# A causal convolution over two blocks of rows: what it hands on is formed by VectorE in PSUM, not copied out by ScalarE

## The chip, the cores and the metric

The kernel runs on the 8 cores of one Trainium2 chip, each with its own rows of the input; nothing passes between cores. The time is the device time of the slowest core, in microseconds (us). TensorE is called PE here, VectorE DVE, ScalarE ACT, GpSimd POOL, as in the profile.

## The reference

One layer: a gated linear attention (a delta rule over 1024 rows and 32 value heads of width 128), then a layer norm, an expert layer (8 experts, the best 2 of each row), and a layer norm. The change touches the step between the projection and the attention, a causal convolution of 4 taps along the rows, for each channel by itself:

```python
mixed = hidden_states @ W_qkv
x = jnp.transpose(mixed, (0, 2, 1))
x = jnp.pad(x, ((0, 0), (0, 0), (KCONV - 1, 0)))
y = jax.lax.conv_general_dilated(x, conv_w[:, None, :], (1,), 'VALID', feature_group_count=CONV_DIM, ...)
mixed = _silu(jnp.transpose(y, (0, 2, 1)))
q, k, v = jnp.split(mixed, [KEY_DIM, 2 * KEY_DIM], axis=-1)
...
    S = S * jnp.exp(gt)[..., None, None]
    kv_mem = jnp.einsum('bhk,bhkv->bhv', kt, S)
    delta = (vt - kv_mem) * bt[..., None]
    S = S + kt[..., None] * delta[:, :, None, :]
    o = jnp.einsum('bhk,bhkv->bhv', qt, S)
```

## The kernel before

A core owns 512 of the 1024 rows of one batch entry (its own rows, `OWN`) and goes through the 512 rows ahead of them too (`PRE`), for the state that they leave. The loop is over 16 key heads; each head has the two kinds in turn, and g = 2 x head + kind counts them. For each g there are four projections of 128 channels: j = 0 the key, 1 the query, 2 and 3 the two values. PE writes one into a PSUM bank of 512 columns, a column a row. The query of the rows ahead is not needed, but its last three columns are, so PE makes 4 columns of it.

The convolution of projection j (steps named `A_p0` to `A_p3`) is done by two engines. ACT copies the bank, times the newest tap's weight, to `conv` (L1178), and signals `conv_started`. DVE adds the three older taps in place (L1390), each a multiply and add of the bank shifted by 1, 2 or 3 columns: 128x511, 128x510 and 128x509. The first columns of the own rows need the last three columns of the rows ahead. For these ACT copies, with the rows ahead, the bank's last three columns to `tail` (L1182), and with the own rows DVE adds from `tail` what reaches over the border: 128x1, 128x2 and 128x3, between the wide taps. Each tap waits for the one whose columns it adds to, by a semaphore.

Behind it: ACT's tanh (`A_s`, L1191), DVE's gate (`A_s`, L1401), PE's transpose (`A_t`, L934). The rest of a head, in names: `B_kk` DVE's scaled key products (L1425), from which POOL sets a diagonal (L1629) and forms the inverse of pairs (L1637), which PE transposes in `B_t2` (L986); `B_q0` to `B_x5` the doubling of that inverse; `L_` the chunks of the rows ahead and `F_` those of the own rows, one after another through the state: `ks` state times key and the residual (L1473), `w0`, `bw`, `cw` and `sw` further products and their corrections on DVE (L1488, L1497, L1515); `O_qm` the outputs (L1527), `O_out` the output projection (L1553).

What each engine does, and in what sequence, is written out by hand: `ORDER` for the regular rounds (3 to 14, 12 of them), `FIRST` for rounds 0 to 2, `LAST` for round 15 and the drain, one table for each engine. `A_p3/1:1` there is step A_p3 with the own rows of the round before. Every engine works its table off in order and waits where a semaphore isn't there yet. The banks are handed out in the order of PE's table, three to the `A_` steps and two to `L_`, `F_` and `O_`; before PE writes a bank it waits for the reader of what was in it, so `L_ks0` waits for DVE's `O_qm0`, and `F_sw0` for DVE's `L_ks1`.

## Time and profile before

| | us |
|---|---|
| time, median of 3 runs | 1142.85 (1141.75 to 1143.03) |
| profiled execution, span of the slowest core | 1141.1 |
| spans of the 8 cores in it | 1134.1 to 1141.1 |
| PE busy | 1100.0 (96%) |
| DVE busy | 882.5 (77%) |
| ACT busy | 878.5 (77%) |
| POOL busy | 629.8 (55%) |

The rows further down are of one profiled execution, of its slowest core, core 5; its own time is given only as the span, which is 1.75 us under the median of the runs. The first 30 us prepare tables, the attention runs to about 950 us, the expert layer after that; in the steady stretch from 200 to 800 us the granted clock of PE is 1.00. In a row in order of time stand the start and the length in us, the engine (PEld is PE's load of weights, which a product begins with), the line, the operation, what it writes and reads, its columns, and how often it follows on itself; in brackets the idle time of the engine ahead of it and what ended it. Two operations on an engine overlap at their ends, so the distance from start to start is what one costs the queue, and the length is what a waiting engine sees.

### The profile page before, as it was taken

To read this page: it belongs to the slowest core of one execution; us is meant where nothing else is said; L and a number is where in the kernel's file an instruction comes from. 1 tells how busy PE (TensorE), PEld (TensorE's weight loads), DVE (VectorE), ACT (ScalarE), POOL (GpSimd) and SP (SyncE) were. 2 spreads that over 40 slices of the span, in tenths; PEclk is the share of its full clock that TensorE was granted. 3 is DMA by queue.
4 is the path that set the end of the run, shared out by engine and by line. 5 is a ranking of instruction groups with operands and counts; after the bars stand their busy time and mean duration, and the time that the engine had idled before them with its cause. 6 is when DMAs were issued, how large, how long until landed. Compare 5 with 4: busy or idle time off the path is not lost. (4 is left out here: it accounts for less than half of the span.)

```text
span 1141.1 us, 30124 instructions; the slowest of 8 cores (1134.1 to 1141.1 us)
## 1 busy us (share of the span) xinstructions
PE 1100.0 (96%) x10633; PEld 977.6 (86%) x10633; DVE 882.5 (77%) x1957; ACT 878.5 (77%) x2369; POOL 629.8 (55%) x695
## 2 busy tenths in 40 slices
...
DMA packets 38561, 33.10 MB, mean 29 GB/s; under 512 B 5264, under 2 KB 34192, under 8 KB 38416
## 3 DMA queue, kind: packets, MB, share of 16 engines
...
HBM read 30.65 MB, written 0.52 MB: 27 GB/s over the span
## 5 line engine op out<-in xcount | busy, mean ns | idle before, releaser
L1390 DVE SCALAR_TENSOR_TENSOR at_conv<-bank,conv_w,at_conv 128x511 f32<-128x511 f32 x336 | 250.0, 744 | 5.0 <-ACT at_tail L1182 1.6
L660 PE MATMUL bank<-x_s,w_s 128*128 128x512 f32 (+1 forms) x768 | 197.0, 390 | 0.9 <-PEq L328 0.9
L660 PEld LDWEIGHTS bank<-x_s,w_s 128*128 128x128 f32 x768 | 131.9, 190 | 22.0 <-issue 1.1
L1614 POOL TENSOR_SCALAR_AFFINE_SELECT at_spread<-tab_g 128x1024 fp32r<-128x1024 f32 x64 | 76.1, 1188 | 61.3 <-PE bank L962 47.5
L1452 DVE TENSOR_TENSOR at_x_l<-bank,level_mask 128x512 f16<-128x512 f32 x128 | 88.0, 687 | 26.0 <-PE bank L1001 25.1
L1045 PE MATMUL bank<-at_resid_r,at_inv_t 128*128 128x128 f32 x512 | 104.7, 290 | 3.2 <-ACT at_resid_r L1301 1.6
L1271 ACT ACTIVATE at_inv<-bank 128x512 f16<-128x512 f32 x160 | 97.5, 610 | 11.7 <-PE bank L1019 9.6
L1629 POOL TENSOR_SCALAR_AFFINE_SELECT at_b_t<-at_b_t 128x1024 f32<-128x1024 f32 x32 | 40.0, 1251 | 117.3 <-DVE at_b_t L1425 117.3
L1653 POOL TENSOR_TENSOR at_k_dec<-at_k_tok,at_last_decay 128x256 f32<-128x256 f32 x112 | 68.4, 613 | 65.4 <-PE bank L1045 65.2
L1276 ACT ACTIVATE at_inv_h<-bank 128x512 f16<-128x512 f32 x160 | 97.6, 610 | 0.0
L1178 ACT ACTIVATE at_conv<-bank,conv_w 128x512 f32<-128x512 f32 x112 | 79.1, 706 | 19.8 <-PE bank L660 14.1
L1045 PEld LDWEIGHTS bank<-at_resid_r,at_inv_t 128*128 128x128 f32 x512 | 81.2, 190 | 13.1 <-DVE at_resid_r L1488 4.6
L1045 PE MATMUL bank<-at_w_val,at_b_t 128*128 128x128 f32 x512 | 81.4, 286 | 2.4 <-DVE at_o_tok L1527 1.5
L1001 PEld LDWEIGHTS bank<-at_inv,at_b_h 128*128 128x128 f16 x1536 | 62.5, 98 | 23.9 <-issue 9.9
L1401 DVE SCALAR_TENSOR_TENSOR at_silu<-at_silu,at_conv 128x512 f32<-128x512 f32 x112 | 79.9, 724 | 2.5 <-ACT at_silu L1191 2.4
L1013 PE MATMUL bank<-at_inv_h,at_x_l 128*128 128x64 f16 x1536 | 77.7, 193 | 3.0 <-DVE at_x_l L1452 2.6
L1497 DVE TENSOR_TENSOR at_w_val<-at_w_val,bank 128x256 f32<-128x256 f32 x128 | 53.5, 418 | 34.4 <-PE bank L1045 32.0
L1001 PE MATMUL bank<-at_inv,at_b_h 128*128 128x64 f16 x1536 | 77.4, 193 | 2.0 <-ACT at_inv L1262 1.2
L1637 POOL TENSOR_TENSOR at_inv_h<-at_b_t,pair_mask 128x1024 f16<-128x1024 f32 x32 | 77.5, 2423 | 2.5
L1788 PE MATMUL bank<-moe_xT,moe_w_s 128*128 128x512 f32 x336 | 77.7, 390 | 0.1
L1249 ACT ACTIVATE at_decay<-bank,tab_b 128x128 f32<-128x128 f32 x256 | 75.1, 409 | 2.6 <-PE bank L962 2.3
L1045 PE MATMUL bank<-at_w_val,at_k_dec 128*128 128x128 f32 x448 | 74.7, 289 | 2.4 <-DVE at_w_val L1497 0.8
(200 smaller groups left out, 3100.3 us busy)
## 6 DMA issues: line engine op xcount, KB each, us to landing
...
```

Source lines behind the costliest of these rows:

```text
L660: last = nc.tensor.matmul(out, w_s[:, a, kt, j * P:(j + 1) * P], x_s[:, b, kt, cols], start=(n == 0), stop=(n == KT * 3 - 1))
L1001: last = mm(bank_b[0][:, u * P // 2:(u + 1) * P // 2], b_h[:, g % 2, u, :], even_blocks(inv[:, g % 2, u, :], s), start=True, stop=True)
L1013: last = mm(bank_b[1][:, u * P // 2:(u + 1) * P // 2], x_l[l][:, u, :], odd_blocks(inv_h[:, g % 2, u, :], s), start=True, stop=True)
L1045: last = mm(c_bank(name, on)[:, h * P:(h + 1) * P], lhs_of(on, h), rhs[:, on.kind, h, :], start=True, stop=True)
L1178: last = copy(conv[:, j % 2], bank[:], ACT.Copy, scale=conv_w[:, g // KINDS, tap:tap + 1])
L1271: copy(even_blocks(inv[:, g % 2], s), bank_b[0][:].rearrange(shaped, u=UNITS, s=s), ACT.Copy).then_inc(inv_ready[l].sem, 1)
L1276: copy(odd_blocks(new, s), bank_b[1][:].rearrange(shaped, u=UNITS, s=s), ACT.Copy).then_inc(inv_t_ready[l].sem, 1)
L1390: tap = nc.vector.scalar_tensor_tensor(rows, ahead, weight, rows, ALU.mult, ALU.add)
L1401: nc.vector.scalar_tensor_tensor(silu[:, j % 2], silu[:, j % 2], 1.0, conv[:, j % 2], ALU.add, ALU.mult).then_inc(silu_done[j], 1)
L1452: nc.vector.tensor_tensor(even_blocks(x_l[l][:], s), bank_b[0][:].rearrange("p (u k s) -> p u k s", u=UNITS, s=s), mask.to_broadcast([P, U ...
L1637: nc.gpsimd.tensor_tensor(inv_h[:, g % 2], b_t[:, g % SLOTS], consts["pair_mask"][:].unsqueeze(1).to_broadcast([P, UNITS, P]), ALU.mult).t ...
L1788: last = mm(psum[2 * (m % 2) + w][:], w_of(e, a, w, kt)[:, m * P:(m + 1) * P], xT[:, x, kt, :], start=(n == 0), stop=(n == 3 * KT - 1))
```

## The change

`tail` becomes `carry`: not the last three columns themselves, but what they add to the first three of the next rows, already weighted and summed. DVE forms it from the bank in three steps (`carry_step`): the oldest weight times the last three columns, plus the next weight times the last two, plus the third times the last. With the own rows a single operation then writes the first three columns of `conv`: newest weight times the bank, plus `carry`.

ACT loses its 64 tail copies, 4 a head, and with them its part of the step for the query of the rows ahead, which DVE now does alone; PE's bank is given back by DVE's new semaphore `query_carried`. DVE's small operations go from 12 a head to 16: with the own rows 4 instead of 12, with the rows ahead 12 instead of none. In the tables `A_p1` of the rows ahead leaves ACT's order and enters DVE's, in regular rounds like this:

```diff
 "scalar":
-        A_p3/1:1 B_x4/0:1 A_b0/1:1 B_q5/0:1 A_p1/0:0 O_qm1/1:1 L_rr0/0:0 B_x5/0:1 A_s2/1:1 W_3/1:1 L_w00/0:0 F_rr0/0:0
+        A_p3/1:1 B_x4/0:1 A_b0/1:1 B_q5/0:1 O_qm1/1:1 L_rr0/0:0 B_x5/0:1 A_s2/1:1 W_3/1:1 L_w00/0:0 F_rr0/0:0 F_w00/0:0
 "vector":
-        L_sw1/1:1 A_p3/1:1 O_qm1/1:1 F_ks0/0:0 B_kk/1:1 A_s2/1:1 L_bw0/0:0 L_cw0/0:0 F_bw0/0:0 L_sw0/0:0 F_cw0/0:0
+        L_sw1/1:1 A_p3/1:1 A_p1/0:0 O_qm1/1:1 F_ks0/0:0 B_kk/1:1 A_s2/1:1 L_bw0/0:0 L_cw0/0:0 F_bw0/0:0 L_sw0/0:0
```

The same three times in `FIRST` and once in `LAST`; the tables of PE and POOL are as they were. The code:

```diff
                 if j == QUERY and on % KINDS == PRE:
-                    return conv_started[j], on + 1
+                    return query_carried, on // KINDS + 1
...
@@ -1167,20 +1166,11 @@
 
                 def emit(g):
                     wait(act, proj_done[j], g + 1)
-                    bank = a_bank(name, g)
-                    newest = bank[:, COLS - TAIL:]
-                    if j == QUERY and g % KINDS == PRE:
-                        newest = bank[:, 1:TAPS]
-                    else:
-                        before, count = same_place_before(j, g)
-                        wait(act, silu_done[before], count)
-                        tap = (j + 1) * TAPS - 1
-                        last = copy(conv[:, j % 2], bank[:], ACT.Copy, scale=conv_w[:, g // KINDS, tap:tap + 1])
-                    if g % KINDS == PRE:
-
-                        wait(act, conv_done[j], counted(j, g - 1))
-                        last = copy(tail[:, j, :], newest, ACT.Copy)
-                    last.then_inc(conv_started[j], 1)
+                    before, count = same_place_before(j, g)
+                    wait(act, silu_done[before], count)
+                    tap = (j + 1) * TAPS - 1
+                    copy(conv[:, j % 2], a_bank(name, g)[:], ACT.Copy,
+                         scale=conv_w[:, g // KINDS, tap:tap + 1]).then_inc(conv_started[j], 1)
                 return emit
 
             def tanh_conv(j):
@@ -1368,31 +1358,67 @@
         @block.vector
         def _(dve):
             taps = 0
+            carried = [0] * PROJ
 
             def convolve(j):
 
                 def emit(g):
                     nonlocal taps
-                    if j == QUERY and g % KINDS == PRE:
+                    out, bank = conv[:, j % 2], a_bank(f"A_p{j}", g)
+                    only_carry = j == QUERY and g % KINDS == PRE
+
+                    def weight(k):
+                        return conv_w[:, g // KINDS, j * TAPS + k:j * TAPS + k + 1]
+
+                    last = bank[:, 1:TAPS] if only_carry else bank[:, COLS - TAIL:]
+
+                    def carry_step(k):
+                        rows = carry[:, j, 0:TAIL - k]
+                        if k == 0:
+                            return nc.vector.tensor_scalar(rows, last, weight(0), None, ALU.mult)
+                        wait(dve, tap_done, carried[j])
+                        return nc.vector.scalar_tensor_tensor(rows, last[:, k:], weight(k), rows, ALU.mult, ALU.add)
+
+                    if only_carry:
+                        wait(dve, proj_done[j], g + 1)
+                        for k in range(TAIL):
+                            step = carry_step(k)
+                            if k < TAIL - 1:
+                                step.then_inc(tap_done, 1)
+                                taps += 1
+                                carried[j] = taps
+                        step.then_inc(query_carried, 1)
                         return
-                    out, bank = conv[:, j % 2], a_bank(f"A_p{j}", g)
-                    wait(dve, conv_started[j], g + 1)
-                    pieces = 2 if g % KINDS == OWN else 1
+                    wait(dve, conv_started[j], counted(j, g))
+                    if g % KINDS == OWN:
+                        if j == QUERY:
+                            wait(dve, query_carried, g // KINDS + 1)
+                        else:
+                            wait(dve, tap_done, carried[j])
+                        nc.vector.scalar_tensor_tensor(out[:, 0:TAIL], bank[:, 0:TAIL], weight(TAIL), carry[:, j, :],
+                                                       ALU.mult, ALU.add).then_inc(tap_done, 1)
+                        taps += 1
+                    tapped = taps
                     for k in reversed(range(TAIL)):
                         back = TAIL - k
-                        weight = conv_w[:, g // KINDS, j * TAPS + k:j * TAPS + k + 1]
-                        for piece in range(pieces):
-                            if back > 1:
-
-                                wait(dve, tap_done, taps - pieces + 1)
-                            rows = out[:, back:] if piece == 0 else out[:, 0:back]
-                            ahead = bank[:, 0:COLS - back] if piece == 0 else tail[:, j, TAIL - back:]
-                            tap = nc.vector.scalar_tensor_tensor(rows, ahead, weight, rows, ALU.mult, ALU.add)
-                            if back < TAIL or piece < pieces - 1:
-                                tap.then_inc(tap_done, 1)
+                        if back > 1 or g % KINDS == OWN:
+                            wait(dve, tap_done, tapped)
+                        if back == TAIL and g % KINDS == PRE:
+                            carry_step(back - 1).then_inc(tap_done, 1)
+                            taps += 1
+                            carried[j] = taps
+                        tap = nc.vector.scalar_tensor_tensor(out[:, back:], bank[:, 0:COLS - back], weight(k),
+                                                             out[:, back:], ALU.mult, ALU.add)
+                        if back < TAIL:
+                            tap.then_inc(tap_done, 1)
+                            taps += 1
+                            tapped = taps
+                            if g % KINDS == PRE:
+                                carry_step(back - 1).then_inc(tap_done, 1)
                                 taps += 1
-                            else:
-                                tap.then_inc(conv_done[j], 1)
+                                carried[j] = taps
+                        else:
+                            tap.then_inc(conv_done[j], 1)
                 return emit
 
             def gate(j):
```

DVE's order of instructions, before, in a regular round, from A_p3 with the own rows to A_s2 with the same rows (bank2 holds the projection, bank7 the outputs):

```order
L1390 SCALAR_TENSOR_TENSOR at_conv<-bank2,conv_w,at_conv 128x511
L1390 SCALAR_TENSOR_TENSOR at_conv<-at_tail,conv_w,at_conv 128x1
L1390 SCALAR_TENSOR_TENSOR at_conv<-bank2,conv_w,at_conv 128x510
L1390 SCALAR_TENSOR_TENSOR at_conv<-at_tail,conv_w,at_conv 128x2
L1390 SCALAR_TENSOR_TENSOR at_conv<-bank2,conv_w,at_conv 128x509
L1390 SCALAR_TENSOR_TENSOR at_conv<-at_tail,conv_w,at_conv 128x3
L1527 SCALAR_TENSOR_TENSOR at_o_tok<-bank7,tab_c,at_o_tok 128x128 x2
L1473 SCALAR_TENSOR_TENSOR at_resid<-bank6,tab_c,at_v_tok 128x128 x2
L1425 TENSOR_TENSOR at_b_t<-bank5,at_decay 128x1024
L1401 SCALAR_TENSOR_TENSOR at_silu<-at_silu,at_conv 128x512
```

The same place in the changed kernel:

```order
L1398 SCALAR_TENSOR_TENSOR at_conv<-bank2,conv_w,at_carry 128x3
L1410 SCALAR_TENSOR_TENSOR at_conv<-bank2,conv_w,at_conv 128x511
L1410 SCALAR_TENSOR_TENSOR at_conv<-bank2,conv_w,at_conv 128x510
L1410 SCALAR_TENSOR_TENSOR at_conv<-bank2,conv_w,at_conv 128x509
L1378 TENSOR_SCALAR at_carry<-bank1,conv_w 128x3
L1380 SCALAR_TENSOR_TENSOR at_carry<-bank1,conv_w,at_carry 128x2
L1380 SCALAR_TENSOR_TENSOR at_carry<-bank1,conv_w,at_carry 128x1
L1553 SCALAR_TENSOR_TENSOR at_o_tok<-bank7,tab_c,at_o_tok 128x128 x2
L1499 SCALAR_TENSOR_TENSOR at_resid<-bank6,tab_c,at_v_tok 128x128 x2
L1451 TENSOR_TENSOR at_b_t<-bank5,at_decay 128x1024
L1427 SCALAR_TENSOR_TENSOR at_silu<-at_silu,at_conv 128x512
```

The small taps are gone from between and behind the wide ones, one operation that reads `at_carry` stands ahead of them, and the query's three carry steps stand between the convolution and the outputs.

DVE's order at the key's convolution with the rows ahead (A_p0), from F_cw0 to the residual of L_ks1, before:

```order
L1497 TENSOR_TENSOR at_w_val<-at_w_val,bank7 128x256
L1390 SCALAR_TENSOR_TENSOR at_conv<-bank2,conv_w,at_conv 128x511
L1390 SCALAR_TENSOR_TENSOR at_conv<-bank2,conv_w,at_conv 128x510
L1390 SCALAR_TENSOR_TENSOR at_conv<-bank2,conv_w,at_conv 128x509
L1473 SCALAR_TENSOR_TENSOR at_resid<-bank6,tab_c,at_v_tok 128x128 x2
```

The same place in the changed kernel:

```order
L1523 TENSOR_TENSOR at_w_val<-at_w_val,bank7 128x256
L1410 SCALAR_TENSOR_TENSOR at_conv<-bank2,conv_w,at_conv 128x511
L1378 TENSOR_SCALAR at_carry<-bank2,conv_w 128x3
L1410 SCALAR_TENSOR_TENSOR at_conv<-bank2,conv_w,at_conv 128x510
L1380 SCALAR_TENSOR_TENSOR at_carry<-bank2,conv_w,at_carry 128x2
L1380 SCALAR_TENSOR_TENSOR at_carry<-bank2,conv_w,at_carry 128x1
L1410 SCALAR_TENSOR_TENSOR at_conv<-bank2,conv_w,at_conv 128x509
L1499 SCALAR_TENSOR_TENSOR at_resid<-bank6,tab_c,at_v_tok 128x128 x2
```

One carry step has come between the first two wide taps, and two between the second and the third. The convolutions of the two values with the rows ahead change in the same way.

## Rows read from the trace of the kernel before

**Rows 1.** The page's first line and its table of engines
```profile
span 1141.1 us, 30124 instructions; the slowest of 8 cores (1134.1 to 1141.1 us)
...
PE 1100.0 (96%) x10633; PEld 977.6 (86%) x10633; DVE 882.5 (77%) x1957; ACT 878.5 (77%) x2369; POOL 629.8 (55%) x695
```

**Rows 2.** Busy us (x instructions) of each engine, 300 to 820 us
```profile
300.00:820.00 520.00, 517.57 (x5506) 465.65 (x5505) 458.57 (x1028) 470.20 (x1322) 305.24 (x352) 1.00 0.07 21
```

**Rows 3.** Order of time; PE's weight loads of B_t2: start us, us long
```profile
461.15 0.59 PEld L986 LDWEIGHTS bank<-ident_h,at_inv_h 128*128 128x128 f16 x8
...
517.24 0.59 PEld L986 LDWEIGHTS bank<-ident_h,at_inv_h 128*128 128x128 f16 x8
...
573.02 0.58 PEld L986 LDWEIGHTS bank<-ident_h,at_inv_h 128*128 128x128 f16 x8
```

**Rows 4.** Order of time, DVE: first value's convolution, own rows
```profile
561.27 0.75 DVE L1390 SCALAR_TENSOR_TENSOR at_conv<-bank,conv_w,at_conv 128x511 f32<-128x511 f32 x1
561.93 0.21 DVE L1390 SCALAR_TENSOR_TENSOR at_conv<-at_tail,conv_w,at_conv 128x1 f32<-128x1 f32 x1
562.06 0.74 DVE L1390 SCALAR_TENSOR_TENSOR at_conv<-bank,conv_w,at_conv 128x510 f32<-128x510 f32 x1
...
563.63 0.60 DVE L1515 SCALAR_TENSOR_TENSOR at_state<-at_state,tab_c,bank 128x128 f32<-128x128 f32 x2
```

**Rows 5.** The same, DVE: key's convolution, rows ahead, and its successor
```profile
572.76 2.31 DVE L1390 SCALAR_TENSOR_TENSOR at_conv<-bank,conv_w,at_conv 128x511 f32<-128x511 f32 x3
574.99 0.60 DVE L1473 SCALAR_TENSOR_TENSOR at_resid<-bank,tab_c,at_v_tok 128x128 f32<-128x128 f32 x2
```

**Rows 6.** The same, DVE: two small operations, the second dependent
```profile
30.65 0.18 DVE L614 TENSOR_SCALAR pre_a_log<-pre_a_log 128x32 f32<-128x32 f32 x1
30.87 0.42 DVE L615 TENSOR_TENSOR pre_g_all<-pre_g_all,pre_a_log 128x256 f32<-128x256 f32 x1
```

**Rows 7.** The same, ACT: a tail copy and its successor
```profile
516.30 0.16 ACT L1182 ACTIVATE at_tail<-bank 128x3 f32<-128x3 f32 x1
516.35 0.60 ACT L1228 ACTIVATE at_v_tok<-bank 128x512 f32<-128x512 f32 x1
```

**Rows 8.** The same, 563 to 573 us: PE's weight loads, DVE, GpSimd
```profile
563.99 0.75 PEld L660 LDWEIGHTS bank<-x_s,w_s 128*128 128x128 f32 x6
...
569.73 0.42 PEld L934 LDWEIGHTS bank<-ident,at_silu 128*128 128x128 f32 x4
570.33 0.30 PEld L1045 LDWEIGHTS bank<-at_resid_r,at_inv_t 128*128 128x128 f32 x2 [0.18 <-DVE at_resid_r L1488]
...
566.38 0.21 DVE L1390 SCALAR_TENSOR_TENSOR at_conv<-at_tail,conv_w,at_conv 128x3 f32<-128x3 f32 x1
566.69 0.61 DVE L1527 SCALAR_TENSOR_TENSOR at_o_tok<-bank,tab_c,at_o_tok 128x128 f32<-128x128 f32 x2
...
568.88 0.68 DVE L1401 SCALAR_TENSOR_TENSOR at_silu<-at_silu,at_conv 128x512 f32<-128x512 f32 x1
...
570.60 2.37 POOL L1637 TENSOR_TENSOR at_inv_h<-at_b_t,pair_mask 128x1024 f16<-128x1024 f32 x1
```

**Rows 9.** The same: PE's weight load of F_sw0
```profile
575.71 0.52 PEld L1045 LDWEIGHTS bank<-at_w_val,at_k_dec 128*128 128x128 f32 x4
```

**Rows 10.** The same, 586 to 589 us: DVE, and PE's load of L_ks0
```profile
586.15 2.31 DVE L1390 SCALAR_TENSOR_TENSOR at_conv<-bank,conv_w,at_conv 128x511 f32<-128x511 f32 x3
588.37 0.60 DVE L1527 SCALAR_TENSOR_TENSOR at_o_tok<-bank,tab_c,at_o_tok 128x128 f32<-128x128 f32 x2
...
589.09 0.30 PEld L1034 LDWEIGHTS bank<-at_state,at_kT 128*128 128x128 f32 x2 [0.21 <-issue]
```

**Rows 11.** The same, two heads earlier: DVE, and PE's load of L_ks0
```profile
474.29 2.31 DVE L1390 SCALAR_TENSOR_TENSOR at_conv<-bank,conv_w,at_conv 128x511 f32<-128x511 f32 x3
476.81 0.61 DVE L1527 SCALAR_TENSOR_TENSOR at_o_tok<-bank,tab_c,at_o_tok 128x128 f32<-128x128 f32 x2 [0.22 <-issue]
...
477.54 0.30 PEld L1034 LDWEIGHTS bank<-at_state,at_kT 128*128 128x128 f32 x2 [0.52 <-issue]
```

More of the change, by code:

```diff
@@ new lines @@
+        A_p0/3 L_rr0/3 B_x3/1 L_w00/3 B_q4/1 A_t2/2 A_s0/3 A_t3/2 B_x4/1 B_round/2 A_p1/3 D_0/3 A_t0/3 B_q5/1 B_t2/2
+        L_rr1/3 A_p2/3 B_x5/1 W_3/3 B_x0/2 A_b0/3 A_s1/3 L_w01/3 W_1/3 B_x1/2 A_p3/3 D_1/3 B_x2/2 A_s2/3 A_t1/3 B_x3/2
+        B_q4/2 W_2/3 B_x4/2 L_rr0/4 B_q5/2 A_s3/3 F_rr0/4 B_x5/2 F_w00/4 L_w00/4 B_round/3 A_p0/4 A_t2/3 B_t2/3 A_b1/3
+        A_s0/4 A_p2/4 L_rr1/4 F_rr1/4 L_w01/4 O_qm0/4 B_x0/3 A_s2/4 A_t0/4 F_w01/4 B_x1/3 D_0/4 A_b0/4 A_p3/4 B_x2/3
+        D_1/4 O_qm1/4 L_rr0/5 A_p0/5 A_s3/4 L_w00/5 B_x3/3 A_t3/3 B_q4/3 A_t2/4 A_s0/5 A_z/4 B_round/4 F_rr0/5 B_x4/3
@@ L148 @@
         L_ks1/2 B_qk/1 A_p2/2 L_bw1/2 B_q1/1 A_p3/2 L_cw1/2 A_n0/2 B_q2/1 L_sw1/2 A_s3/2 A_s2/2 B_q3/1 L_ks0/3 A_p0/3
-        B_kk/2 L_bw0/3 A_s0/3 L_cw0/3 L_sw0/3 A_p1/3 L_ks1/3 A_n0/3 B_q0/2 A_p2/3 B_q1/2 A_s1/3 B_q2/2 A_p3/3 B_q3/2
-        L_bw1/3 L_cw1/3 A_s2/3 A_n1/3 L_ks0/4 L_sw1/3 B_kk/3 F_ks0/4 A_s3/3 F_bw0/4 L_bw0/4 F_cw0/4 L_cw0/4 A_p0/4
-        L_sw0/4 F_sw0/4 A_s0/4 L_ks1/4 F_ks1/4 B_q0/3 A_p2/4 O_qm0/4 B_qk/3 B_q1/3 L_bw1/4 A_s2/4 L_cw1/4 F_bw1/4
-        A_n0/4 L_sw1/4 B_q2/3 F_cw1/4 L_ks0/5 A_p3/4 O_qm1/4 B_q3/3 A_p0/5 B_kk/4 L_bw0/5 F_sw1/4 A_s3/4 F_ks0/5
@@ L153 @@
-        L_cw0/5 A_z/4 L_sw0/5 A_s0/5 F_bw0/5 L_ks1/5 B_q0/4 F_cw0/5 A_p1/5 B_q1/4 F_sw0/5 A_s1/5 F_ks1/5 A_z/5
+        A_p1/2 B_kk/2 L_bw0/3 A_s0/3 L_cw0/3 L_sw0/3 A_p1/3 L_ks1/3 A_n0/3 B_q0/2 A_p2/3 B_q1/2 A_s1/3 B_q2/2 A_p3/3
+        B_q3/2 L_bw1/3 L_cw1/3 A_s2/3 A_n1/3 L_ks0/4 L_sw1/3 B_kk/3 F_ks0/4 A_s3/3 F_bw0/4 L_bw0/4 F_cw0/4 L_cw0/4
+        A_p0/4 L_sw0/4 F_sw0/4 A_s0/4 L_ks1/4 F_ks1/4 B_q0/3 A_p2/4 O_qm0/4 A_p1/4 B_qk/3 B_q1/3 L_bw1/4 A_s2/4 L_cw1/4
+        F_bw1/4 A_n0/4 L_sw1/4 B_q2/3 F_cw1/4 L_ks0/5 A_p3/4 O_qm1/4 B_q3/3 A_p0/5 B_kk/4 L_bw0/5 F_sw1/4 A_s3/4
@@ L154 @@
+        F_ks0/5 L_cw0/5 A_z/4 L_sw0/5 A_s0/5 F_bw0/5 L_ks1/5 B_q0/4 F_cw0/5 A_p1/5 B_q1/4 F_sw0/5 A_s1/5 F_ks1/5 A_z/5
     """),
@@ L193 @@
-        O_qm0/1 F_w01/1 B_x5/-1 A_z/1 A_t2/-1 O_qm1/1 F_rr0/2 F_w00/2 O_sq/1 A_z/2 O_gt/1 F_rr1/2 O_qm0/2 F_w01/2
-        O_qm1/2 F_rr0/3 F_w00/3 A_z/3 O_sq/2 O_gt/2 F_rr1/3 O_qm0/3 F_w01/3 O_qm1/3 O_sq/3 O_gt/3
+        B_q4/-4 A_p3/-3 B_x4/-4 B_q5/-4 A_s2/-3 B_x5/-4 F_rr0/-2 O_qm1/-3 W_3/-3 L_w00/-2 A_p0/-2 A_b1/-3 F_w00/-2
+        A_s3/-3 B_round/-3 B_t2/-3 A_s0/-2 A_t2/-3 A_t3/-3 A_p2/-2 L_rr1/-2 O_sq/-3 B_x0/-3 L_w01/-2 W_z/-3 F_rr1/-2
+        A_t0/-2 B_x1/-3 O_gt/-3 D_0/-2 O_qm0/-2 L_rr0/-1 A_s2/-2 F_w01/-2 A_p3/-2 B_x2/-3 L_w00/-1 A_b0/-2 D_1/-2
@@ new lines @@
+        A_p0/-1 A_s3/-2 B_x3/-3 B_q4/-3 A_s0/-1 A_z/-2 F_rr0/-1 B_x4/-3 O_qm1/-2 A_t2/-2 B_round/-2 A_p1/-1 B_q5/-3
+        F_w00/-1 B_t2/-2 B_x5/-3 L_rr1/-1 O_sq/-2 L_w01/-1 B_x0/-2 A_t0/-1 A_t3/-2 A_s1/-1 D_0/-1 B_x1/-2 F_rr1/-1
+        O_gt/-2 O_qm0/-1 A_z/-1 F_w01/-1 B_x2/-2 A_t1/-1 A_p2/-1 B_x3/-2 L_rr0/0 B_q4/-2 A_b0/-1 A_p3/-1 D_1/-1 F_rr0/0
+        B_x4/-2 B_q5/-2 O_qm1/-1 B_x5/-2 A_b1/-1 L_w00/0 A_s3/-1 F_w00/0 A_s2/-1 B_round/-1 O_sq/-1 B_t2/-1 L_rr1/0
+        L_w01/0 W_z/-1 B_x0/-1 O_gt/-1 B_x1/-1 F_rr1/0 O_qm0/0 F_w01/0 A_z/0 L_rr0/1 L_w00/1 B_x2/-1 A_t3/-1 F_rr0/1
@@ L195 @@
+        O_qm1/0 B_x3/-1 F_w00/1 B_q4/-1 O_sq/0 L_rr1/1 W_z/1 L_w01/1 B_x4/-1 B_q5/-1 F_rr1/1 O_gt/0 O_qm0/1 F_w01/1
+        B_x5/-1 A_z/1 A_t2/-1 O_qm1/1 F_rr0/2 F_w00/2 O_sq/1 A_z/2 O_gt/1 F_rr1/2 O_qm0/2 F_w01/2 O_qm1/2 F_rr0/3
+        F_w00/3 A_z/3 O_sq/2 O_gt/2 F_rr1/3 O_qm0/3 F_w01/3 O_qm1/3 O_sq/3 O_gt/3
     """),
     "vector": places("""
-        L_bw1/-3 B_q2/-4 A_n0/-3 L_ks0/-2 O_qm0/-3 L_cw1/-3 B_q3/-4 L_sw1/-3 A_n1/-3 F_bw1/-3 F_ks0/-2 F_cw1/-3
-        A_p2/-3 A_p3/-3 B_kk/-3 A_s2/-3 O_qm1/-3 L_bw0/-2 A_p0/-2 L_cw0/-2 A_s3/-3 L_sw0/-2 F_bw0/-2 F_cw0/-2 L_ks1/-2
+        L_bw1/-3 B_q2/-4 A_n0/-3 L_ks0/-2 O_qm0/-3 L_cw1/-3 B_q3/-4 L_sw1/-3 A_n1/-3 F_bw1/-3 F_ks0/-2 F_cw1/-3 A_p2/-3
```

68 lines of the change are left out of this document (27 added, 41 removed).

## The prediction

> **What bounds the kernel now.** Three views, in this order. First the page's table of engines [rows 1]: TensorE (PE) shows 96% of the span, DVE and ScalarE (ACT) 77% each. The shares mix the steady stretch with the start and the expert layer behind it, so second the busy time of a window in the steady stretch [rows 2]: of 520 us PE is busy 517.57, its weight loads 465.65, ACT 470.20, DVE 458.57. That looks like a kernel that only TensorE bounds, with 61 us of DVE idleness to put new work into. But PE's busy time is modelled and overlaps, and all four engines run orders written out by hand, so the question is at which places PE's next row starts right behind a row of DVE. Third, therefore, the rows of one head in order of time, engine by engine. A head repeats in 55.78 us (the weight loads of B_t2 start at 517.24 and 573.02, [rows 3]).
>
> Three places have PE at DVE's heels. (a) A_t2 loads at 569.73, 0.17 us behind the end of A_s2's gate (568.88 + 0.68); and B_kk, in the same DVE run, feeds GpSimd, whose pair inverse ends at 570.60 + 2.37 = 572.97, and B_t2 loads at 573.02 [rows 3, 8]. (b) DVE's L_ks1 ends at 574.99 + 0.60 = 575.59, and PE's F_sw0, which takes the bank that L_ks1 read, loads at 575.71 [rows 5, 9]. (c) DVE's O_qm0 ends at 588.37 + 0.60 = 588.97, and L_ks0, in the bank that O_qm0 read, loads at 589.09 [rows 10]. In each DVE ran without a gap for some microseconds, and a convolution lies in that run.
>
> One accident in the trace tests (c). At 476.81 the DVE stood for 0.22 us at "issue", after a convolution that began at 474.29: 2.52 us from start to start, where the same pair two heads later takes 2.22 (586.15 to 588.37). PE's L_ks0 came at 477.54, only 0.12 us behind the late O_qm0's end, and B_t2 of that head came 56.09 us after the one before (461.15 to 517.24), where 55.78 is regular [rows 3, 10, 11]. So 0.3 us lost on DVE at this place became 0.3 us of the program, and nothing gave it back.
>
> **The change, part by part.**
>
> *ScalarE.* Per head four tail copies go (64 in all), 0.16 us each, but they start 0.05 us before their successor [rows 7]: what goes is about 0.05 us of ACT's queue each, 0.2 us a head, and DVE's start signal comes some 0.05 us sooner. At the three places above it is not ACT's signal that DVE waits for. I take nothing; if ACT were what PE waits for, and all 0.16 counted, it would be 4 x 0.16 = 0.64 a head (a rival).
>
> *DVE, own rows (4 projections a head).* Before, six taps, three wide and three small: 561.27 to 563.63 = 2.36 us. The small one lies between two wide ones, each start to start 0.66 and then 0.13 (561.27, 561.93, 562.06) [rows 4]. Without small ones, three wide taps that wait for each other take 572.76 to 574.99 = 2.23 [rows 5]. So three small taps of 0.21 us cost 0.13 together: they fill the wait of the next wide tap for the one before, which is (2.31 - 0.74)/2 = 0.78 from start to start; the last wide one gives way after 0.66. After, one small operation comes first and the wide tap behind it waits for its end: 0.21 + 0.04, the 0.04 from two dependent small operations elsewhere (0.18 long, 0.22 apart) [rows 6]. Sum 0.25 + 0.78 + 0.78 + 0.66 = 2.47: +0.11.
>
> *DVE, rows ahead (key and two values).* Before 2.23. After: wide, carry, wide (0.79, the carry is hidden), then 0.66 to the second carry, which the third must wait for, 0.25, then 0.13 and the last wide 0.66: 2.49, so +0.26, call it +0.27 with the extra waits.
>
> *DVE, the query's rows ahead.* New on DVE: three carry steps in a chain, 0.25 + 0.25 + 0.13 = 0.63, placed between A_p3 and O_qm1. Its projection loads from 563.99, 0.75 us long, while DVE is in A_p3 until 566.5, so it waits for nothing there [rows 8]. The next user of its bank, A_b1, comes some 8 us later.
>
> The trace has no carry step that reads the bank. Bounds: as cheap as the small taps behind a wide one, 0.13 each (query 0.39, rows ahead +0.14, own rows 0), or every one exposed at 0.25 (query 0.75, rows ahead +0.50). I take the chain above, because its waits are those of rows that I have; the tail's taps are the same operation with the same number of columns.
>
> Here a rule can be weighed. Six taps against three [rows 4, 5] cost 0.13 us. By the Trainium skill, "VectorE: DVE Perf Modes", The DRAIN you can't avoid, an operation's flush cannot be skipped and one should minimise the count of operations, not the waits; then three small taps would cost 0.63 us, and the trace disagrees here.
>
> *What it is worth.* Place (a): two own convolutions and the query's chain, 0.11 x 2 + 0.63 = 0.85, less the 0.18 us for which DVE stood ahead of O_qm1 (566.38 + 0.13 to 566.69) [rows 8] = 0.67. Behind it wait B_kk, GpSimd's two steps and B_t2: 0.67 late, with 0.05 to spare. A_t2 is late by about 0.62, and at PE's next wait on DVE, L_cw0 at 570.33, its 0.18 idleness takes part of it [rows 8]: 0.45 is left. Place (b) adds the key's 0.27 to that 0.45: 0.72, which covers the 0.67. Place (c): two value convolutions, 0.54, in full. Together 1.26 us a head. The own convolutions of key and query (+0.11 each) lie in runs behind which DVE waits for PE or ACT 0.4 to 1 us, and I cost them at nothing; without that cover 0.2 a head.
>
> The tables have 12 regular rounds: 12 x 1.26 = 15.1. Rounds 1, 2 and 15 are ordered otherwise, and I take half, 1.9 (13.5 rounds' worth in all). The first head, where ACT did the query's tail ahead of the key's copy, wins about what it loses: 0. Sum 17.0. Against the profiled span of 1141.1 [rows 1] that is 1158.1; the median of the runs is 1.75 above that span, so 1159.8, of which I take 1159, since small covers that I haven't seen only shrink it. By the bounds: cheap carries give 0.39 - 0.18 = 0.21 at (a), 0.14 more at (b), 0.28 at (c), 0.6 a head, 8 in all: 1151; all exposed gives 0.8, 0.5 and 1.0, less 0.2, 2.1 a head: 1168.
>
> **The rivals.**
> - *Only (c) counts.* (a) and (b) rest on my reading of order; only (c) has the accident behind it. Against it: 0.05 to 0.17 us of spare room [rows 3, 8, 9]. 0.54 x 13.5 = 7.3: 1150.
> - *No change.* DVE is idle 61 of 520 us, 6.6 a head, and gets 1.9 more a head (4 x 0.11 + 3 x 0.27 + 0.63); it moves into the gaps. Against it the accident [rows 11]. 1143. The Trainium skill's "Perfetto Trace Analysis", Identifying the Most-Contended Engine, would have one look at TensorE alone; by that the change is worth nothing.
> - *Faster.* ACT is what PE waits for: it is busier than DVE in the steady stretch, and each tail copy held its queue in front of a store that feeds PE. It decides if the places at DVE's heels are in truth at ACT's, and DVE's 1.9 us find gaps. 0.64 x 15 = 9.6 less: 1133. Against it: the copies overlap their successors, 0.05 us each [rows 7], which makes this 3 us at best, 1140.
> - *Every operation counts in full*, the rule above as a mechanism: 0.21 us for each added and removed small operation. Place (a) has two own convolutions with two small operations fewer each, -0.84 + 0.63, no delay; (b) gets 0.63, (c) 1.26: 1.9 a head, times 13.5 is 26: 1169. The six taps' 2.36 us speak against it [rows 4].
>
> **How the numbers follow.** A measurement of this kernel tells about 0.2%, 2.3 us, from no change. Chances: the forecast with its sizes (1154 to 1166) 0.52; only (c), or cheap carries (1146 to 1154) 0.22; dearer, with the full count (over 1166) 0.06; no change 0.11; faster 0.09. The range 1145 to 1167 leaves out the faster case, part of no change and part of the dearest. Slower 0.80, same 0.11, faster 0.09.
>
> **What would show it.** In the profile after: a head repeats every 57.0 us; rows-ahead convolutions 2.5 us from start to start of what follows; the query's chain 0.63 before O_qm1; L_ks0 still 0.12 us behind O_qm0, F_sw0 behind L_ks1; DVE's idle time a head falling from 6.6 to about 6, not to 4.7. I am wrong if the head stays at 55.8 with these durations (then PE had room), if the small operations on the bank take much less or more than 0.21 us, or if PE's loads at the three places start well behind DVE's ends.

## The result, and the profile after

The changed kernel takes 1180.1 us (median of 4 runs) where the kernel before took 1142.8 in runs beside it: ratio 1.029, 95% interval 1.020 to 1.037. A median here counts all runs, a ratio and its interval only the fast ones (of these four it leaves out one of 1285.4 us, with four cores at a mean granted clock of 0.81 to 0.83), so the ratio is not the quotient of the two medians, 1.033. The forecast was 1159, its range 1145 to 1167, so the sign was right and the size was not: 37 us were lost where 16 were forecast. On two other chips the same code took 1166.4 and 1165.2, ratio 1.021 (1.018 to 1.024, and 1.019 to 1.023). So the change costs some 23 us on those two; on the first chip some 15 more came with a lower clock.

The page's table of engines, of the slowest core after, to be held against [rows 1]:

```profile
span 1179.4 us, 30221 instructions; the slowest of 8 cores (1158.0 to 1179.4 us)
PE 1122.0 (95%) x10633; PEld 994.9 (84%) x10633; DVE 900.3 (76%) x2021; ACT 876.6 (74%) x2305; POOL 632.7 (54%) x695
```

ACT has 64 instructions fewer, DVE 64 more. Two cores, 6 and 7, stand apart from the other six: cores 0 to 3 and 5 span 1175.9 to 1178.5 us, core 7 spans 1159.9. One core of each sort comes next, with its windows (stretch, length, busy time of PE, PEld, DVE, ACT and POOL, granted clock, DMA):

```profile
core 4: 1179.4 us, clock 0.965
...
core 6: 1158.0 us, clock 0.992
```

```profile
300.00:820.00 520.00, 505.89 (x5342) 453.32 (x5341) 455.67 (x1034) 456.07 (x1254) 301.95 (x346) 1.00 0.07 20
1040.00:1150.00 110.00, 110.00 (x562) 98.01 (x561) 41.45 (x70) 42.19 (x58) 73.28 (x37) 0.81 0.22 72
```

```profile
300.00:820.00 520.00, 506.18 (x5344) 453.32 (x5343) 455.50 (x1032) 455.97 (x1250) 300.72 (x345) 1.00 0.07 20
1040.00:1150.00 110.00, 109.87 (x657) 98.11 (x657) 48.17 (x85) 43.50 (x61) 74.36 (x41) 1.00 0.19 64
```

The first pair of rows is core 4, the second core 6. In the attention they do the same. In the expert layer core 4 was granted 0.81 of the full clock, core 6 all of it, and core 4 got through 562 matmuls in a stretch in which core 6 did 657. Six cores end 16 to 21 us after cores 6 and 7. The loss in the attention is read on core 6.

A head, by the weight loads of B_t2. Before, it took 55.78 [rows 3]; B_t2 comes twice a head, and the one between,

```profile
545.89 0.46 PEld L986 LDWEIGHTS bank<-ident_h,at_inv_h 128*128 128x128 f16 x8
```

parts the head into 28.65 (517.24 to here) and 27.13 (to 573.02, with place (a) in it). After:

```profile
555.26 0.46 PEld L985 LDWEIGHTS bank<-ident_h,at_inv_h 128*128 128x128 f16 x8
...
583.07 0.59 PEld L985 LDWEIGHTS bank<-ident_h,at_inv_h 128*128 128x128 f16 x8
...
612.69 0.35 PEld L985 LDWEIGHTS bank<-ident_h,at_inv_h 128*128 128x128 f16 x6
```

(The last row shows only the first 6 of its 8 loads.) 27.81 and 29.62, 57.43 together: +1.65, not +1.26. The part with place (a) grew from 27.13 by 0.68, the one with (b) and (c) from 28.65 by 0.97. PE is busy 506.18 of the 520 us where it was 517.57 [rows 2]; DVE hardly changed, 455.50 for 458.57: fewer heads fit, and a head has 50.3 us of DVE where it had 49.2 (the busy time over the number of heads in the window).

Place (a), DVE and then PE's loads ([rows 4, 8]). An own-rows convolution, the query's chain, O_qm1:

```profile
573.65 0.21 DVE L1398 SCALAR_TENSOR_TENSOR at_conv<-bank,conv_w,at_carry 128x3 f32<-128x3 f32 x1
573.90 2.32 DVE L1410 SCALAR_TENSOR_TENSOR at_conv<-bank,conv_w,at_conv 128x511 f32<-128x511 f32 x3
576.13 0.21 DVE L1378 TENSOR_SCALAR at_carry<-bank,conv_w 128x3 f32<-128x3 f32 x1
576.38 0.47 DVE L1380 SCALAR_TENSOR_TENSOR at_carry<-bank,conv_w,at_carry 128x2 f32<-128x2 f32 x2
576.77 0.60 DVE L1553 SCALAR_TENSOR_TENSOR at_o_tok<-bank,tab_c,at_o_tok 128x128 f32<-128x128 f32 x2
...
579.84 0.42 DVE L1514 TENSOR_TENSOR at_resid_r<-at_resid,bank 128x256 fp32r<-128x256 f32 x1 [0.23 <-PE bank L1044]
580.86 0.42 DVE L1523 TENSOR_TENSOR at_w_val<-at_w_val,bank 128x256 f32<-128x256 f32 x1 [0.59 <-PE bank L1044]
```

```profile
577.49 0.30 PEld L1044 LDWEIGHTS bank<-at_resid_r,at_inv_t 128*128 128x128 f32 x2 [0.61 <-issue]
577.52 0.41 PE L1044 MATMUL bank<-at_resid_r,at_inv_t 128*128 128x128 f32 x2 [0.45 <-DVE at_o_tok L1553]
...
580.38 0.30 PEld L1044 LDWEIGHTS bank<-at_resid_r,at_inv_t 128*128 128x128 f32 x2 [0.18 <-DVE at_resid_r L1514]
```

The convolution takes 2.48, the chain 0.64. Behind it stand a load that the prediction had left out and a wait that it had spent. PE's L_w00, at 577.49, writes the bank that O_qm1 read: it loads 0.12 behind the end of O_qm1 (576.77 + 0.60 = 577.37), after 0.61 us in which PE loaded nothing, and its product names O_qm1 as what ended the wait. Before, it came 0.13 behind that end (566.69 + 0.61), but without idleness, in the row of PE's loads

```profile
567.43 0.30 PEld L1045 LDWEIGHTS bank<-at_resid_r,at_inv_t 128*128 128x128 f32 x2
```

So before PE was not yet held there, but it had only some 0.01 us to spare, and nearly the whole delay of O_qm1 reaches L_w00. And PE's 0.18 ahead of L_cw0 is still 0.18, DVE's 0.23 and 0.59 are still that: all of them lie behind L_w00 and moved with it. The path by GpSimd, which the prediction had, moved by the same amount: its inverse ends at 583.02, still 0.05 ahead of B_t2.

Place (b), key with the rows ahead, and PE's F_sw0 ([rows 5, 9]):

```profile
582.82 0.74 DVE L1410 SCALAR_TENSOR_TENSOR at_conv<-bank,conv_w,at_conv 128x511 f32<-128x511 f32 x1
583.48 0.21 DVE L1378 TENSOR_SCALAR at_carry<-bank,conv_w 128x3 f32<-128x3 f32 x1
583.61 0.74 DVE L1410 SCALAR_TENSOR_TENSOR at_conv<-bank,conv_w,at_conv 128x510 f32<-128x510 f32 x1
584.26 0.53 DVE L1380 SCALAR_TENSOR_TENSOR at_carry<-bank,conv_w,at_carry 128x2 f32<-128x2 f32 x2
584.71 0.74 DVE L1410 SCALAR_TENSOR_TENSOR at_conv<-bank,conv_w,at_conv 128x509 f32<-128x509 f32 x1
585.37 0.60 DVE L1499 SCALAR_TENSOR_TENSOR at_resid<-bank,tab_c,at_v_tok 128x128 f32<-128x128 f32 x2
```

```profile
586.08 0.52 PEld L1044 LDWEIGHTS bank<-at_w_val,at_k_dec 128*128 128x128 f32 x4 [0.35 <-issue]
586.11 0.68 PE L1044 MATMUL bank<-at_w_val,at_k_dec 128*128 128x128 f32 x4 [0.26 <-DVE at_resid L1499]
```

2.55 us instead of 2.23: +0.32. The two carry steps next to each other take 0.53, where the query's take 0.47. The likely reason stands in the code: it has two waits between them, that of the next wide tap and that of the third step, where the query's chain has one. F_sw0 loads 0.11 behind the end of L_ks1. At (c) the same: L_ks0 loads at 600.11, 0.11 behind the end of O_qm0 (599.40 + 0.60), and two value convolutions of 2.54 and 2.56 us, start to start, lie ahead where both took 2.22:

```profile
599.40 0.60 DVE L1553 SCALAR_TENSOR_TENSOR at_o_tok<-bank,tab_c,at_o_tok 128x128 f32<-128x128 f32 x2
...
600.11 0.30 PEld L1033 LDWEIGHTS bank<-at_state,at_kT 128*128 128x128 f32 x2 [0.84 <-issue]
600.14 0.67 PE L1033 MATMUL bank<-at_state,at_kT 128*128 128x256 f32 x2 [0.75 <-DVE at_o_tok L1553]
```

### The profile page after: what moved, and what is told of

Read it like the earlier page. It is cut to its first block and busy times, and to the rows that moved or that the text cites. A ratio compares the mean times of both kernels' runs of the same rounds, so it can differ in the third digit from the quotient of the medians.

```text
span 1179.4 us, 30221 instructions; the slowest of 8 cores (1158.0 to 1179.4 us)
## 1 busy us (share of the span) xinstructions
PE 1122.0 (95%) x10633; PEld 994.9 (84%) x10633; DVE 900.3 (76%) x2021; ACT 876.6 (74%) x2305; POOL 632.7 (54%) x695
## 5 line engine op out<-in xcount | busy, mean ns | idle before, releaser
L1814 PE MATMUL bank<-moe_xT,moe_w_s 128*128 128x512 f32 x336 | 89.4, 433 | 0.0
L1814 PEld LDWEIGHTS bank<-moe_xT,moe_w_s 128*128 128x128 f32 x336 | 73.0, 219 | 14.2
L1033 PE MATMUL bank<-at_state,at_kT 128*128 128x256 f32 x224 | 72.1, 404 | 9.6 <-DVE at_o_tok L1553 9.0
```

The costliest lines, as they stand in the source:

```text
L1814: last = mm(psum[2 * (m % 2) + w][:], w_of(e, a, w, kt)[:, m * P:(m + 1) * P], xT[:, x, kt, :], start=(n == 0), stop=(n == 3 * KT - 1))
```

## Experiments

Three groups of four, each group on a chip of its own beside the kernel before (1142.8 to 1143.7 there). "Head" is the distance of B_t2's loads as above, in one head of the profiled execution: the part with (a) plus the part with (b) and (c).

| kernel | us | ratio (95%) | head |
|---|---|---|---|
| 1 changed kernel, second chip | 1166.4 | 1.021 (1.018 to 1.024) | 27.80 + 29.65 |
| 2 query's carry left to ACT | 1159.1 | 1.015 (1.012 to 1.018) | 27.16 + 29.66 |
| 3 before, DVE padded | 1168.9 | 1.024 (1.021 to 1.026) | 27.40 + 29.89 |
| 4 before, later start | 1155.4 | 1.012 (1.009 to 1.014) | |
| 5 query's carry alone | 1148.4 | 1.005 (1.004 to 1.007) | 27.56 + 28.64 |
| 6 the values' carry alone | 1154.2 | 1.010 (1.008 to 1.011) | 27.15 + 29.31 |
| 7 query's chain behind L_bw0 | 1158.0 | 1.013 (1.012 to 1.015) | 27.16 + 29.62 |
| 8 as 7, carry steps earlier | 1148.4 | 1.005 (1.004 to 1.007) | 27.17 + 29.03 |
| 9 before, no tail copies of key and values | 1142.7 | 1.0005 (0.9994 to 1.0015) | |
| 10 as 9, nor their taps from the tail | 1141.3 | 0.9998 (0.9987 to 1.0008) | 27.08 + 28.71 |
| 11 changed kernel, third chip | 1165.2 | 1.021 (1.019 to 1.023) | |
| 12 as 5, chain behind L_bw0 | 1142.4 | 1.0004 (0.9993 to 1.0016) | 27.16 + 28.66 |

**1, 4 and 11: the clock in the expert layer.** The changed kernel as it is, twice, and the kernel before made late by more filler work at its start:

```diff
-            keep_clock(36)
+            keep_clock(36 + 155)
```

> The changed kernel once more, unchanged. Two parts of its 37 us are to be told apart. Attention theory: DVE's longer runs make every core about 20 us longer, so a core whose granted clock stays at 1.00 spans 1158 to 1162 us. Clock theory: the rest, 18 us, comes from a granted clock of 0.81 in the expert layer on some cores, and it comes back: in this run too some cores show 0.966 over the span and 1175 to 1180 us. Rival, that the 0.81 was an accident of that chip and hour: all cores at 0.99 and the time about 1161 us, 1.016 of before.

> The kernel before with 155 more filler transposes of PE in the first wait of the preparation, some 17 us at full clock, so that everything behind comes later and nothing else changes. Attention theory says nothing here but plus 15 to 20 us: 1156 to 1162 on a core at clock 1.00. Clock theory, that the fall to 0.81 is met when the expert layer is reached later: some cores at 0.966 and the time near 1177. Rival, that the fall comes from PE's idleness inside the attention: all cores at 0.99.

> The changed kernel once more, word for word. Theory (the 18 us in the expert layer on some cores, at a granted clock of 0.81, came with the first chip or its hour): 1163 to 1167, 20 to 24 us above before, every core at a mean granted clock near 0.99. Rival (the kernel brings the lower level on in many of its executions, and the second chip was the exception): about 1179, with two or more cores at 0.967.

A window of the changed kernel in the expert layer on the second chip, core 7:

```profile
1040.00:1150.00 110.00, 109.86 (x640) 97.39 (x639) 46.82 (x78) 45.91 (x65) 78.13 (x41) 1.00 0.26 72
```

The attention is as on the first chip (PE 505.88 us busy of 520, a head 27.80 + 29.65); the clock is 1.00 in the expert layer, and in the seven runs that the two ratios count no core's mean fell under 0.985. Coming late doesn't bring the lower level either: in the late kernel (11.7 us late, less than the 17 expected) it was 0.989 or more in the runs that its ratio counts. What brought it on the first chip stays open. The code alone doesn't; but on that chip the kernel before stayed at 1141.75 to 1143.03 us in its four runs, and the changed kernel had the lower level on two cores or more in each of its four, so a part of the change in it is not ruled out there.

**2, 5, 6: the parts of the change.** A list `CARRY` says for which projections DVE forms the carry; the others run the old code, query included. It is (0, 2, 3), (1,) and (2, 3); where the query isn't in it, the tables of ACT and DVE are those of before.

```diff
+                if j not in CARRY:
+                    return emit
```

> The change for key and values alone; the query keeps the tail copied by ACT and its small taps. Attention theory: at place (a) only one own convolution's 0.13 is left, and less than the 0.18 us for which DVE stood there, so 0.0; (b) 0.33 and (c) 0.66 stay: 1.0 a head, 13.5 x 1.0 = 13 us, a core at clock 1.00 spans 1152 to 1154. Rival, that the query's chain is hidden (place (a) not critical): 1158. With the clock at 0.81 in the expert layer 18 us more on those cores: 1171.

> Only the query's carry is formed by DVE (the chain of three ahead of O_qm1, and the own query's small first operation); key and values keep ACT's tail copies and DVE's taps from the tail. Theory (the costs of the three places add up, 1.66 us a head in the changed kernel, of which the query's chain is 0.64 less the 0.18 for which DVE stood there anyway): 0.45 to 0.6 a head, 6 to 8 us: 1149 to 1151. Rival (the places hide one another, so that each alone costs nearly the whole): 1157 or more. Rival (the chain alone fits DVE's idle time): 1143.

> Only the carry of the two values is formed by DVE; key and query keep ACT's tail. Theory: place (c) gets two rows-ahead convolutions of +0.33 each, 0.66 a head, and place (a) two own ones of +0.12 each less the 0.18 that DVE stood, 0.06: 0.7 a head, 9 to 10 us: 1152 to 1153. Rival (only the number of operations counts, and these are 2 fewer a head on own rows and 3 more ahead of each): 1143 to 1146. With the query-only kernel and the key's 0.33 a head the parts should sum to the changed kernel's 23 us within 2.

B_t2's loads in the kernel with the query's carry alone:

```profile
547.25 0.46 PEld L987 LDWEIGHTS bank<-ident_h,at_inv_h 128*128 128x128 f16 x8
...
574.81 0.59 PEld L987 LDWEIGHTS bank<-ident_h,at_inv_h 128*128 128x128 f16 x8
...
603.45 0.46 PEld L987 LDWEIGHTS bank<-ident_h,at_inv_h 128*128 128x128 f16 x8
```

With the values' alone:

```profile
553.12 0.46 PEld L988 LDWEIGHTS bank<-ident_h,at_inv_h 128*128 128x128 f16 x8
...
580.27 0.59 PEld L988 LDWEIGHTS bank<-ident_h,at_inv_h 128*128 128x128 f16 x8
...
609.58 0.46 PEld L988 LDWEIGHTS bank<-ident_h,at_inv_h 128*128 128x128 f16 x8
```

The query alone adds 0.43 to the first part and nothing to the second: about its 0.64 less the 0.18 for which DVE stood. The values alone add 0.02 and 0.66, twice 0.33. With the key's 0.33 the second part is 29.64, and kernel 2 shows 29.66. Nothing much hides behind anything else: 0.64 + 0.25 for the two own convolutions - 0.18 = 0.71 in the first part and 3 x 0.33 = 0.99 in the second make 1.70 where the changed kernel has 1.65. In whole runs too the query (kernel 5, +0.5%) and the rest (kernel 2, +1.5%) sum to the +2.1% of both. Kernels 5 and 6 came within 2 us of what was expected; kernel 2's time lies 3 us above its heads' 12 x 1.04, which the regular rounds don't explain.

**3: a delay of DVE alone.** The kernel before, with operations on a scrap tile where the change adds its own: a chain of three ahead of O_qm1, two behind each rows-ahead convolution.

```diff
+            def pad_step(i, wait_before):
...
+                nc.vector.scalar_tensor_tensor(pad[:, i], pad[:, i], 1.0, pad[:, i], ALU.mult,
+                                               ALU.max).then_inc(pad_done, 1)
...
                     if j == QUERY and g % KINDS == PRE:
+                        for i in range(TAIL):
+                            pad_step(0, True)
...
+                    if g % KINDS == PRE:
+                        settled = padded
+                        for i in (1, 2):
+                            wait(dve, pad_done, settled)
+                            pad_step(i, False)
```

> The kernel before with nothing of the change but its delay on DVE: three small dependent operations on a scrap tile where the query's carry steps stand, and two small independent ones behind each convolution with the rows ahead. The result is as before. Attention theory: 0.63 - 0.18 = 0.45 at (a), 0.26 at (b), 0.52 at (c): 1.2 a head, 17 us, a core at clock 1.00 spans 1154 to 1157. Rival, that it is ACT's or the bank's part in the change that costs: 1141. For the clock: if the 0.81 comes with a later or thinner stretch ahead of the expert layer, it shows here too and the time is 1174; if it comes with something in the changed code, the clock stays at 0.99.

It lost more than expected. The chain took 0.48 and the values' pairs 0.14 each, as meant, but the key's pair took 0.95. DVE, and POOL at the same time, on core 5:

```profile
590.17 1.03 DVE L1378 SCALAR_TENSOR_TENSOR at_pad<-at_pad 128x3 f32<-128x3 f32 x2
591.12 0.60 DVE L1490 SCALAR_TENSOR_TENSOR at_resid<-bank,tab_c,at_v_tok 128x128 f32<-128x128 f32 x2
```

```profile
590.02 1.09 POOL L1633 TENSOR_SCALAR_AFFINE_SELECT at_spread<-tab_g 128x1024 fp32r<-128x1024 f32 x1
```

The first of the key's pair ended with POOL's operation, at 591.11 (more below). With the 0.95 counted, the places sum as in the change: 0.48 - 0.18 = 0.30 at (a), where the first part grew by 0.27, and 0.95 + 2 x 0.14 = 1.23 behind, where the second grew by 1.24. None of the change's arithmetic was needed, only DVE's lateness at the three places. (1.51 a head is 18 us of the 26; in the first and last rounds single scrap operations waited for POOL up to 2.26 us.)

**7, 8 and 12: the same work in other places.** In DVE's regular table the query's chain moves into the 0.59 us for which DVE waits ahead of L_cw0:

```diff
-        L_sw1/1:1 A_p3/1:1 A_p1/0:0 O_qm1/1:1 F_ks0/0:0 B_kk/1:1 A_s2/1:1 L_bw0/0:0 L_cw0/0:0 F_bw0/0:0 L_sw0/0:0
+        L_sw1/1:1 A_p3/1:1 O_qm1/1:1 F_ks0/0:0 B_kk/1:1 A_s2/1:1 L_bw0/0:0 A_p1/0:0 L_cw0/0:0 F_bw0/0:0 L_sw0/0:0
```

and in kernel 8 each carry step of the rows ahead comes one wide tap earlier (step, wide, step, wide, step, wide):

```diff
-                        if back == TAIL and g % KINDS == PRE:
-                            carry_step(back - 1).then_inc(tap_done, 1)
+                        if back == 1 and g % KINDS == PRE:
+                            carry_step(0).then_inc(tap_done, 1)
...
                             if g % KINDS == PRE:
-                                carry_step(back - 1).then_inc(tap_done, 1)
+                                carry_step(back).then_inc(tap_done, 1)
```

> The changed kernel with one edit in the table of DVE's regular rounds: the query's chain stands behind L_bw0, where DVE waits 0.59 us for PE before L_cw0, not ahead of O_qm1. Nothing else differs, so DVE does the same work. Theory (the chain costs because it stands in front of O_qm1, whose bank PE's L_w00 takes): place (a) falls from 0.67 to 0.06 a head, 12 x 0.6 = 7 us less than the changed kernel's 1165: 1157 to 1159. Rival (it is DVE's added work that counts, wherever it stands): 1165. Rival (in the new place it delays L_cw0 by all of it): 1165 too, and then the trace shows DVE's L_cw0 0.6 us behind PE's product.

> As the kernel with the query's chain behind L_bw0, and with the rows ahead the carry's steps one place earlier: first the oldest weight's step, then wide, step, wide, step, wide, so that no carry step waits for another one right behind it. Theory: a rows-ahead convolution takes 0.13 + 0.78 + 0.78 + 0.66 = 2.35 to 2.40 us instead of 2.55, 3 x 0.17 x 12 = 6 us less than the kernel with the chain alone moved: 1151 to 1153. Rival (the carry steps on the bank's last columns cost by number): no change against it, 1157 to 1159. Neither expects it under the kernel before.

> Only the query's carry by DVE, and its chain behind L_bw0, in DVE's 0.59 us wait for PE. Theory (place (a)'s 0.45 a head goes, the own query's +0.11 lies under a wait of DVE): 1142 to 1144, level with the kernel before, 5 less than the same with the chain ahead of O_qm1. Rival (part of that kernel's 5 us comes from the own query's convolution or from rounds outside the regular ones): 1145 to 1147. Rival (ACT's relief shows once DVE's cost is gone): under 1141.

The chain in its new place, DVE in kernel 12:

```profile
570.32 0.42 DVE L1559 TENSOR_TENSOR at_resid_r<-at_resid,bank 128x256 fp32r<-128x256 f32 x1 [0.22 <-PE bank L1046]
570.65 0.21 DVE L1423 TENSOR_SCALAR at_carry<-bank,conv_w 128x3 f32<-128x3 f32 x1
570.90 0.47 DVE L1425 SCALAR_TENSOR_TENSOR at_carry<-bank,conv_w,at_carry 128x2 f32<-128x2 f32 x2
571.33 0.42 DVE L1568 TENSOR_TENSOR at_w_val<-at_w_val,bank 128x256 f32<-128x256 f32 x1
```

L_cw0 starts 1.01 behind L_bw0, where it is 1.02 in the changed kernel, with nothing between them (579.84 to 580.86): the chain costs nothing. Kernel 7 takes 0.65 out of the first part, 12 brings kernel 5 back to the kernel before. And a rows-ahead convolution in kernel 8:

```profile
577.72 0.21 DVE L1378 TENSOR_SCALAR at_carry<-bank,conv_w 128x3 f32<-128x3 f32 x1
577.85 0.74 DVE L1410 SCALAR_TENSOR_TENSOR at_conv<-bank,conv_w,at_conv 128x511 f32<-128x511 f32 x1
578.51 0.21 DVE L1380 SCALAR_TENSOR_TENSOR at_carry<-bank,conv_w,at_carry 128x2 f32<-128x2 f32 x1
578.63 0.74 DVE L1410 SCALAR_TENSOR_TENSOR at_conv<-bank,conv_w,at_conv 128x510 f32<-128x510 f32 x1
579.29 0.21 DVE L1380 SCALAR_TENSOR_TENSOR at_carry<-bank,conv_w,at_carry 128x1 f32<-128x1 f32 x1
579.42 0.74 DVE L1410 SCALAR_TENSOR_TENSOR at_conv<-bank,conv_w,at_conv 128x509 f32<-128x509 f32 x1
580.07 0.60 DVE L1499 SCALAR_TENSOR_TENSOR at_resid<-bank,tab_c,at_v_tok 128x128 f32<-128x128 f32 x2
```

2.35 us; two of the three steps vanish in the wide taps' waits, and three times (2.55 - 2.35) is about the 0.59 that the second part lost. That is 7 us in the 12 regular rounds; the kernel came 3 us under its expectation, and where the rest was won is open. Kernel 8 does exactly the changed kernel's operations and is 18 us faster than it was on the second chip. The Trainium skill, "VectorE: DVE Perf Modes", Rules for kernel authors, would have one count operations and not semaphores; here the count is the same and the waits are the whole difference.

**9 and 10: what DVE and ACT give back.**

These two kernels leave work out: the first three own rows of key and values are not the reference's, in kernel 9 from the second head on, in kernel 10 in every head. They measure what the work costs and could not be used.

```diff
-                    if g % KINDS == PRE:
+                    if g % KINDS == PRE and (j == QUERY or g == 0):
...
-                    pieces = 2 if g % KINDS == OWN else 1
+                    pieces = 2 if g % KINDS == OWN and j == QUERY else 1
```

> The kernel before without ACT's tail copies for key and values (3 a head; only the first head makes them, later heads add the first head's tail, so their first three own rows are not the reference's). The query's step and all of DVE's taps stay. It is ACT's half of the change by itself. Theory (ACT's small copies lie beside other work): 1141 to 1144, no difference. Rival (ACT is what PE waits for at some places, so that the change gains there what it loses on DVE): 3 x 0.05 to 3 x 0.16 us a head, 1136 to 1140.

> As the kernel without tail copies, and without DVE's nine small taps from the tail (key and values, own rows; their first three own rows lack what reaches over the border). DVE does 9 operations fewer a head. Theory: an own-rows convolution falls from 2.36 to 2.23 us; at place (a) DVE already stands 0.18 us for PE's product ahead of O_qm1, so the two conv's 0.26 is hardly worth anything: 1140 to 1144. The delay of DVE costs, its advance doesn't pay. Rival (DVE's time sets the pace both ways): 0.26 a head and more, 1137 to 1140. Rival (each small operation is worth its 0.21 us): 1.9 a head, 1120.

Without its copies ACT gains nothing, and nine DVE operations fewer a head gain nothing either. At place (a) in kernel 10:

```profile
564.62 2.32 DVE L1390 SCALAR_TENSOR_TENSOR at_conv<-bank,conv_w,at_conv 128x511 f32<-128x511 f32 x3
567.24 0.61 DVE L1527 SCALAR_TENSOR_TENSOR at_o_tok<-bank,tab_c,at_o_tok 128x128 f32<-128x128 f32 x2 [0.30 <-ACT at_o_tok L1318]
```

The convolution is shorter and DVE only stands idle longer ahead of O_qm1, 0.30 us where it was 0.10 (566.59 to 566.69 [rows 8]; the 0.18 of the prediction is the same stand, counted from start to start). The row names what it waits for: ACT's store of `at_o_tok` (L1318), which O_qm1 reads too, and not PE's product, as the expectation had it. In the kernel before that store ends at 566.59, just as DVE's last tap does, and PE's L_w00 loads 0.90 us behind the loads ahead of it (566.53 to 567.43), the same 0.90 as behind loads of that size where nothing is waited for (586.52 to 587.42 in the changed kernel). So at (a) three engines arrived together: DVE's lateness costs nearly in full there, and its earliness is worth nothing. At (b) and (c) nothing was made earlier, so for them only the cost of lateness is shown; at (c) PE had stood idle for 0.21 us [rows 10].

No version beat the kernel before; 12, the change for the query alone in a place with room, is level with it.

## Why the prediction missed

- *What bounds the kernel*: held. DVE's lateness at (a), (b) and (c) became the program's, at (a) beyond the 0.18 us of standing (kernels 2, 3, 5, 6).
- *Own-rows convolution* 2.47, +0.11: 2.48 and 2.49, +0.12 and +0.13. *Query's chain* 0.63: 0.64, and 0.46 net of the standing (kernel 5). *Values*, +0.27 each: 0.32 and 0.34; *key*, +0.27: 0.32.
- *Place (a), "0.45 is left"*: this step failed. I took the 0.18 of PE's idleness ahead of L_cw0 as room, without asking what comes before it. L_w00 waits for O_qm1 by its bank, so the whole run L_w00, L_bw0, L_cw0 starts later, its inner waits included, and 0.68 arrives. I had read the row of L_cw0 but not L_w00's, though PE waits for the reader of every bank that it writes, as I had used for F_sw0 and L_ks0.
- *Rows ahead*: the waits of the wide tap and of the third carry step stand in a row ahead of the third step, which I had not counted; from the second step to the wide tap is 0.45 where I had 0.25 + 0.13. Three times 0.06 a head. So the step at (a) and this one are the two terms that were too small: 0.68 for 0.45, and 0.97 for 0.81 (3 x 0.27).
- Together: 1.65 instead of 1.26 a head, 20 us in the 12 regular rounds; some 3 us more lie in the others (kernel 11: 22.4 in all), where I had 1.9. That is 1165, inside the range, and the two chips' figures. That it lies inside owes something to the width of the range: the sum a head was a quarter too small.
- *ACT nothing*: right (kernels 9 and 12). *No change* and *faster* are out, as are *only (c)* (kernel 5 costs 5 us without it) and *every operation in full*: its 1169 is nearer to the two chips' times than my 1159, but it has no delay at (a), where 0.68 came, and kernel 8 costs a quarter with the same operations.
- *The rule that was weighed*: I read the Trainium skill, "VectorE: DVE Perf Modes", The DRAIN you can't avoid, as if every small tap had to cost its 0.21 us. The section also says that a next operation that is not held starts earlier; the 0.13 us from start to start of the small taps, which wait for nothing just ahead of them, agree with that, so the trace doesn't speak against the section as a whole.
- *DVE's idle time a head*: from 6.6 to about 6 was forecast, and it rose to 7.1 (64.5 us of 520, at 57.43 a head). DVE's busy time grew by 1.1 a head and not by 1.9, since the waits of dependent small steps are not busy time, and the head grew by 1.65.
- *The upper bound*: 2.1 us a head times 13.5 rounds is 28, so 1171 and not 1168; the range ended below either.
- *The clock*: I put it at nothing, with no case in which the expert layer runs at another level. This term failed too: the 15 us that put the time outside the range are that, a granted clock of 0.81 on six cores, on the first chip only. They are no part of what was forecast for the attention; their cause is open.
